# An earlier slot for the work beside the second attention, an fp32r spread and bound, and ScalarE for the shift

## The chip, the cores and the metric

The kernel runs on one NeuronCore of a Trainium2 chip. The metric is the device time of one launch in microseconds. Before the change three runs took 754.5, 755.46 and 758.34 us, with a median of 755.46 us.

## The reference

The input `x` has the shape (2, 1024, 128). Four sublayers follow one another, each as `x = x + layernorm(f(layernorm(x)))`:

```python
x = x + _layernorm(_L0_attn_ref(_layernorm(x), ...))   # 16 heads of 8, causal, softmax, projection
x = x + _layernorm(_L0_ffn_ref(_layernorm(x), ...))    # silu(x wg) * (x wu) @ wd, hidden 384
x = x + _layernorm(_L1_attn_ref(_layernorm(x), ...))   # 16 heads of 8, not causal, masked weights
x = x + _layernorm(_L1_ffn_ref(_layernorm(x), ...))    # 16 experts, each token uses 4, plus 2 shared experts
```

The last sublayer computes `y = silu(x gate_e) * (x up_e) @ down_e` for every expert, and sums them with the weights that the router gives to each token. The router takes the best two of four groups, then the best four experts in them, and divides the weights by their sum.

## The kernel before

**Four attentions in a row.** Each layer has an attention per batch element: instance 0 and 1 are the causal layer (72 chunks each), 2 and 3 the second layer (128 chunks each). A chunk is one `scores` step on TensorE (PE: two heads, 128 keys by 512 queries), one exponential of 128x1024 on ScalarE (ACT), in the causal layer a mask of its diagonal blocks on GpSimd (POOL), and one `values` step on PE (probabilities times V). Nine chunks (16 in the second layer) make a pair of heads; VectorE (DVE) then copies the pair's result out of PSUM (`evacuate`, the copy to `o_all`), and PE's first `values` of the next pair waits for that copy. Scores run two chunks ahead of the exponential, `values` two chunks behind it in the causal layer.

**What runs beside them.** Work of other stages is woven into an attention by generators. `yield k` says: go on after chunk k of this attention. PE and ACT use the chunk number as it is, DVE turns it by `pair_at` into the pair ahead of whose copy the work goes. An engine works its instructions in order, so work that stands ahead of a copy holds that copy up. Beside the second attention (instance 1) run for batch 0: the division by the softmax sums and the output projection (`project`, `PROJECT[1]`), the residual and norms (`residual_and_norm`), the transposes (`TURN[1]`), the feed-forward of six items (`feed_forward`, `ITEMS_AT[1]`), again residual and norm, and at last `prepare(2, PREP[2])`: the transposes, the matmuls for q, k and v of instance 2, the split of q and k in three bf16 parts, and the bound. The division needs sums that are stored by DMA from `o_all` (POOL's `store_heads`).

**The norm** needs 1/sqrt(var + eps): either one power on POOL, or on DVE a bit trick and three Newton steps (13 small operations).

**The bound.** A row of the score matrix is shifted by an upper bound of its size, so that the exponential can't overflow: `selk` (the largest |k| of each row, spread to heads) times `absq` (|q|) on PE in fp32; DVE negates it into `shT`, takes the largest (`flag_sq`), and reads a flag that says whether the bound is tight enough (the exact maximum otherwise). `shift_ready` then lets SyncE store `shT` by DMA into the augmented queries `qaug`, and the first `scores` of an attention that isn't chained to the one before (instances 0 and 2) waits for that DMA. POOL splits k at the same time (`split_k`) as DVE splits q.

**The experts.** After the attentions 72 items run (four chunks of 512 tokens by 18 experts). An item is six matmuls for gate and up, three for down, and for the 16 routed experts a `spread_comb`: the column `pick` of an expert, as 128x128 bf16 weights, times `combT`, the routing weights of the tokens in three bf16 parts. The product spreads an expert's weight over all partitions; DVE multiplies it in. The second batch's last norm and routing (`last_chain`, `route(1)`) run on DVE between items, and all that is left of them is worked off in one go at item 51.

Of the kernel before, what the change touches and what calls it, by code (L numbers as in the profile page):

```python
# [16 lines left out]
P = 128  # L17
# [126 lines left out]
def build(nc, x_in, attn0_w, attn1_w, attn1_m, rows_in, consts_in, ffn_in, moe_in, router_in, pick_in, out):  # L144
    ctx = ExitStack()
    with ctx:
# [31 lines left out]
        def at(name, shape, dt, offset):  # L178
# [23 lines left out]
                                          for i, n in enumerate(("q32", "k32", "absq", "rest_q", "rest_k")))  # L202
        xnT = at("xnT", [P, N], F32, XNT_AT)
# [28 lines left out]
        pick = sb("pick", [P, E, P], BF16)  # L232
        combT = sb("combT", [P, B, N], BF16)
# [25 lines left out]
        selk = sb("selk", [P, H])  # L259
# [17 lines left out]
        comb_parts = denT[:, 0:TB * PARTS * E].rearrange("p (t x) -> p t x", t=TB)  # L277
        comb_rest = denT[:, TB * PARTS * E:TB * PARTS * E + TE].rearrange("p (t e) -> p t e", t=TB)
        comb_bf = denT[:, TB * PARTS * E + TE:TB * PARTS * E + TE + TE // 2].bitcast(BF16).rearrange("p (t e) -> p t e", t=TB)
# [45 lines left out]
        def _(sp):  # L325
# [51 lines left out]
            sp.dma_start(pick[:, :, :].bitcast(U16), pick_in).then_inc(sem("pick_loaded"), 16)  # L377
# [23 lines left out]
        def _(pool):  # L401
# [72 lines left out]
            nc.gpsimd.memset(combT[:, :, :].rearrange("p b n -> p (b n)").bitcast(F32), 0.0).then_inc(sem("comb_init"), 1)  # L474
# [24 lines left out]
        def _(act):  # L499
# [12 lines left out]

            def take_v(i, h):
# [6 lines left out]
            def prepare(i, k):  # L520
# [24 lines left out]
                if i in (0, 2):  # L545

                    for part, count in enumerate((1, 3, 4)):
# [3 lines left out]
                        load_q(act, 0, part)  # L551

# [120 lines left out]
        def _(dve):  # L673
# [63 lines left out]
            def residual_and_norm(stage, b, k, i, by_power=(False, False), statistics=True):  # L737
# [52 lines left out]
            def prepare(i, k, on):  # L790
# [9 lines left out]
                nc.vector.tensor_scalar(selk[:, :], sel, kmax[:, 0:1], None, ALU.mult).then_inc(sem("selk_ready", i), 1)  # L800
# [14 lines left out]
                nc.vector.tensor_scalar(shT[:, :], banks(BOUND, 2)[0:H, :], -1.0, None, ALU.mult)  # L815
# [142 lines left out]
            def route(b):  # L958
# [81 lines left out]
                src = comb  # L1040
                for i in range(PARTS):
                    yield
                    step(nc.vector.tensor_copy(comb_bf, src))
                    step(nc.vector.tensor_copy(comb_parts[:, :, i * E:(i + 1) * E], comb_bf))
                    if i + 1 < PARTS:
                        step(nc.vector.tensor_tensor(comb_rest, src, comb_bf, ALU.subtract))
                        src = comb_rest
                dve.sem_inc(sem("routed"), 1)

            def comb_out_of_bank(b):  # L1050
                for h in range(NH2):
                    dve.wait_ge(sem("comb_ps"), NH2 * b + h + 1)
                    nc.vector.tensor_copy(combT[0:PARTS * E, b, h * HALF:(h + 1) * HALF], ps[0:PARTS * E, (5, 6)[h], :]).then_inc(sem("combT_ready"), 1)
# [24 lines left out]
            def beside(i):  # L1078
# [5 lines left out]
                yield from residual_and_norm("attn1", b, ITEMS_AT[i] + UP_SLOTS[i][5] + 7, i, (power, True), statistics=False)  # L1084
# [541 lines left out]
```

## Time and profile before

| | |
|---|---|
| median of three runs | 755.46 us |
| the profiled execution | 752.99 us |
| its span (first to last instruction) | 751.2 us |
| PE busy | 636.5 us (85%) |
| ACT busy | 503.3 us (67%) |
| DVE busy | 394.1 us (52%) |
| POOL busy | 239.9 us (32%) |
| mean granted TensorE clock | 0.947 |

The profiled execution is 2.47 us under the median of the runs, and 1.79 us of it lie outside the span. A share of busy time is a mean over stages: the first 35 us are one chain of DVE and POOL, attentions are paced by PE or ACT, and the experts by PE. PE is the engine in most of the chain that ended last (52% of the span), but a gain in one stage is read from what ends its waits.

### The profile page before, as it was taken

The page shows a single profiled execution, that of the slowest core. Times are in us where ns is not written, and L with a number is a line of the kernel's source. Part 1 is how long each engine was busy: PE and PEld are TensorE (multiplying, and loading weights), DVE is VectorE, ACT ScalarE, POOL GpSimd, SP SyncE. Part 2 cuts the span into 40 slices and gives each one's busy share as a digit, 9 for nine tenths or more (in the row PEclk, how much of TensorE's full clock was granted, in tenths as well). Part 3 has the DMA queues.
Part 4 walks back from the last instruction along what each step waited for, and adds up shares of the span by engine and source line. Part 5 has one row for each costly group of instructions (what it writes and reads, how often), then busy time and mean ns, then how long its engine had stood idle before and what let it go on. Part 6 is the DMA issues. An engine that isn't in the chain of part 4 may idle for free.

```text
span 751.2 us, 11841 instructions
## 1 busy us (share of the span) xinstructions
PE 636.5 (85%) x4356; PEld 276.3 (37%) x4356; DVE 394.1 (52%) x950; ACT 503.3 (67%) x615; POOL 239.9 (32%) x267
## 2 busy tenths in 40 slices
PE   3399899789986578998988879799999999699994
PEld 2123333224433111331221213121167677467772
DVE  2851411674756752444240553920069977977573
ACT  3298799577662479678889968989954554334552
POOL 5442634222134010221200013240045754346563
PEclk9689999999997799999999989999999999989997
DMA  4240013300002410000001660000010000000000
GB/s 152 65 135 3 1 44 94 93 1 2 1 1 56 127 44 1 1 1 0 1 19 26 166 205 5 1 1 1 1 56 1 1 1 1 0 15 14 2 15 14
DMA packets 18580, 25.67 MB, mean 34 GB/s; under 512 B 3224, under 2 KB 10264, under 8 KB 18520
## 3 DMA queue, kind: packets, MB, share of 16 engines
q1 hardware_dynamic: 17016, 21.59, 10.0%
q0 software_dynamic: 640, 2.10, 1.1%
q10 hardware_dynamic: 864, 1.20, 0.6%
q8 instruction: 36, 0.59, 0.3%
q14 instruction: 24, 0.20, 0.1%
HBM read 6.91 MB, written 1.05 MB: 11 GB/s over the span
## 4 chain that ended last, share of the span: by engine, by line
PE 52%; issue 20%; DVE 11%; ACT 10%; POOL 4%; DMA 1%; DVEq 0%; POOLq 0%; ACTq 0%
PE ps L1327 17%; ACT prob L598 10%; PE ps L1302 10%; PE ps L1360 4%; PE ps L1362 4%; PE ps L1361 4%; PE ps L1398 2%; PE ps L1401 2%; PE ps L1399 2%; PE ps L1405 2%; DVE h L917 1%; PE ps L1255 1%; PE ps L1224 1%; DVE h L884 1%; POOL h_lo L426 1%
## 5 line engine op out<-in xcount | busy, mean ns | idle before, releaser
L598 ACT ACTIVATE prob<-ps 128x1024 f32<-128x1024 f32 x400 | 382.8, 1027 | 88.1 <-PE ps L1302 87.0
L1327 PE MATMUL ps<-prob,v_cur 128*32 128x256 f32 (+2 forms) x2304 | 242.4, 488 | 33.8 <-issue 31.7
L1302 PE MATMUL ps<-qaug,kaug 64*128 64x512 bf16 (+3 forms) x896 | 157.8, 375 | 38.2 <-ACT prob L598 17.5
L426 POOL TENSOR_TENSOR h_lo<-h,h_hi 128x512 fp32r<-128x512 f32 x78 | 102.9, 1320 | 129.3 <-ACT h_hi L617 84.5
L1302 PEld LDWEIGHTS ps<-qaug,kaug 64*128 64x128 bf16 x896 | 38.3, 94 | 226.9 <-ACT prob L598 160.8
L842 DVE COPY o_all<-ps 128x512 f32<-128x512 f32 x32 | 22.1, 691 | 147.6 <-PE ps L1327 147.4
L446 POOL TENSOR_SCALAR_AFFINE_SELECT prob<-prob 128x256 f32<-128x256 f32 x128 | 55.0, 449 | 135.5 <-ACT prob L598 134.3
L610 ACT ACTIVATE gate_act<-ps 128x512 f32<-128x512 f32 x72 | 43.1, 599 | 76.4 <-PE ps L1362 76.3
L1327 PEld LDWEIGHTS ps<-prob,v_cur 128*32 128x32 f32 x2304 | 52.1, 109 | 108.7 <-issue 93.7
L1360 PE MATMUL ps<-xT_hi,moe_hi 128*128 128x512 f32 x144 | 69.6, 483 | 5.0 <-DVE h L884 4.6
L917 DVE TENSOR_TENSOR h<-gate_act,ps 128x512 f32<-128x512 f32 x72 | 49.3, 686 | 24.8 <-PE ps L1362 21.1
L617 ACT ACTIVATE h_hi<-h 128x512 fp32r<-128x512 f32 x72 | 45.1, 626 | 22.4 <-DVE h L884 19.3
L1362 PE MATMUL ps<-xT_hi,moe_lo 128*128 128x512 f32 x144 | 57.9, 402 | 0.0
L1361 PE MATMUL ps<-xT_lo,moe_hi 128*128 128x512 f32 x144 | 57.3, 398 | 0.0
L884 DVE TENSOR_TENSOR h<-h,ps 128x512 f32<-128x512 f32 x64 | 44.0, 688 | 15.3 <-PE ps L1405 14.0
L407 POOL TENSOR_TENSOR ln<-ln,minus_half 128x8 f32<-128x8 f32 x14 | 23.0, 1644 | 78.9 <-DVE ln L695 78.7
L1360 PEld LDWEIGHTS ps<-xT_hi,moe_hi 128*128 128x128 f32 x144 | 28.4, 197 | 12.5 <-DVE h L884 4.5
L321 POOL DMA_DIRECT2D denT<-o_all x8 | 5.3, 656 | 86.3 <-issue 86.0
L1401 PE MATMUL ps<-h_lo,moe_hi 128*128 128x512 f32 x72 | 30.6, 425 | 1.5 <-POOL h_lo L426 1.4
L433 POOL TENSOR_TENSOR moe_lo<-moe_raw,moe_hi 128x384 fp32r<-128x384 f32 x18 | 19.5, 1116 | 36.2 <-DVE moe_hi L956 36.2
L1362 PEld LDWEIGHTS ps<-xT_hi,moe_lo 128*128 128x128 f32 x144 | 27.7, 192 | 6.6
L1361 PEld LDWEIGHTS ps<-xT_lo,moe_hi 128*128 128x128 f32 x144 | 27.8, 193 | 5.1
(169 smaller groups left out, 688.0 us busy)
## 6 DMA issues: line engine op xcount, KB each, us to landing
kaug<-kpart SPq DMA_DIRECT2D x48, 96.0 KB
qaug<-qpart SPq DMA_DIRECT2D x48, 96.0 KB
moe_raw<-in_moe SPq DMA_DIRECT2D x18, 192.0 KB, 3.9
ctxT<-o_all SPq DMA_DIRECT2D x8, 256.0 KB, 3.5
denT<-o_all POOLq DMA_DIRECT2D x8, 256.0 KB, 4.6
kaug<-kpart SPq DMA_DIRECT2D x24, 64.0 KB
x<-in_x SPq DMA_DIRECT2D x2, 512.0 KB, 6.0
out<-x SPq DMA_DIRECT2D x4, 256.0 KB, 2.3
```

The source lines that it names most:

```text
L426: nc.gpsimd.tensor_tensor(h_lo[:, r, :], h_32[:, r, :], h_hi[:, r, :].bitcast(F32), ALU.subtract)\
L446: nc.gpsimd.affine_select(out=blk, in_=blk, pattern=[[0, 2], [1, P]], compare_op=ALU.is_ge, fill=0.0, base=0, channel_multiplier=-1)\
L598: nc.scalar.activation(prob[:, g % RING, :, :], ps[:, 2 * (g % SB):2 * (g % SB) + 2, :], ACT.Exp, scale=SCALE[LAYER[i]]).then_inc(sem("exp ...
L617: nc.scalar.activation(h_hi[:, r, :], h_32[:, r, :], ACT.Copy).then_inc(sem("hi"), 1)
L884: nc.vector.tensor_tensor(h_32[:, r, :], h_32[:, r, :], ps[:, bank, :], ALU.mult).then_inc(sem("h"), 1)
L917: nc.vector.tensor_tensor(h_32[:, r, :], gate_act[:, r, :], ps[:, UPS[m % 2], :], ALU.mult)\
L1302: last = nc.tensor.matmul(ps[:, buf + a, col:col + count], kaug[half, p, kt * P:(kt + 1) * P], qaug[half, p, first:first + count], start=T ...
L1327: last = nc.tensor.matmul(ps[j:j + VW, O_BANK, col:col + count], v_cur[:, (PAIRS * i + p) % 3, kt, a, :], prob[:, (BASE[i] + p * n + chunk ...
L1360: nc.tensor.matmul(out, l_hi, r_hi, start=start, stop=False)
L1361: nc.tensor.matmul(out, l_hi, r_lo, start=False, stop=False)
L1362: return nc.tensor.matmul(out, l_lo, r_hi, start=False, stop=stop)
L1401: nc.tensor.matmul(ps[:, DOWN, :], w_hi, h_lo[:, r, :], start=False, stop=stop).then_inc(sem("down"), 1)
```

## The change

A table of chunk numbers moves work beside the second attention forward: the projection from chunks 14 and 18 to 11 and 15, the transposes from 38 and 40 to 30 and 32, the feed-forward from 43 to 35, and `prepare(2)` from 84 (behind the last chunk, 71) to 65. The norm ahead of `prepare(2)` no longer waits for the end of the attention and takes Newton steps on DVE instead of POOL's power. `selk`, `absq`, `pick` and `combT` become fp32r, with two parts of the routing weights instead of three; `pick` is one column per expert, repeated by a stride of zero. For instances 0 and 2 ACT takes |q| (ahead of the copy of q) and the negated shift, which DVE did. The clearing of `combT` on POOL is cut in four, between masks.

```diff
-PROJECT = {1: (14, 18), 2: (6, 10), 3: (13, 17)}
-TURN = {1: (38, 40), 2: (32, 34), 3: (38, 40)}
-ITEMS_AT = {1: 43, 2: 38}
-PREP = {1: 25, 2: 84, 3: 84}
+PROJECT = {1: (11, 15), 2: (6, 10), 3: (13, 17)}
+TURN = {1: (30, 32), 2: (32, 34), 3: (38, 40)}
+ITEMS_AT = {1: 35, 2: 38}
+PREP = {1: 25, 2: 65, 3: 84}
...
-        pick = sb("pick", [P, E, P], BF16)
-        combT = sb("combT", [P, B, N], BF16)
+        pick = sb("pick", [P, E])
+        pick_r = sb("pick_r", [P, E], F32R)
+        combT = sb("combT", [P, B, N], F32R)
...
             def beside_first():
+                for b in range(B):
+                    for h in range(NH2):
+                        yield 2 + 4 * (2 * b + h)
+                        nc.gpsimd.memset(combT[:, b, h * HALF:(h + 1) * HALF].bitcast(F32), 0.0).then_inc(sem("comb_init"), 1)
...
-                yield PREP[2]
-                inverse_deviation()
+                yield PREP[2] + 6
                 split_k(2)
...
+            def take_q(i, bank, h):
+
+                half = slice(h * HALF, (h + 1) * HALF)
+                act.wait_ge(sem("q_ps", i), h + 1)
+                if not CHAINED[i - 1]:
+                    nc.scalar.activation(absq_r[:, half], ps[:, bank, :], ACT.Abs).then_inc(sem("absq_ready", i), 1)
+                nc.scalar.activation(q32[:, half], ps[:, bank, :], ACT.Copy).then_inc(sem("q_taken", i), 1)
...
                         load_q(act, 0, part)
+                        if part == 0:
+                            act.wait_ge(sem("bound_ps", i), 1)
+                            nc.scalar.activation(shT[:, :], banks(BOUND, 2)[0:H, :], ACT.Copy, scale=-1.0).then_inc(sem("shift_copied"), 1)
...
-                yield pair_at(i, k + 5)
+                one, two, three = (3, 6, 10) if i == 1 else (5, 9, 14)
+                yield pair_at(i, k + one)
                 add_scaled(b * TB)
-                yield pair_at(i, k + 9)
+                yield pair_at(i, k + two)
                 moments(x[:, b * TB:(b + 1) * TB, :])
-                if by_power[1] and i == 1:
-                    yield PAIRS
                 inverse_deviation(by_power[1])
-                yield pair_at(i, k + 14)
+                yield pair_at(i, k + three)
...
-                nc.vector.scalar_tensor_tensor(absq[:, :], q32[:, :], -1.0, q32[:, :], ALU.mult, ALU.max).then_inc(sem("absq_ready", i), 1)
+                if CHAINED[i - 1]:
+                    nc.vector.scalar_tensor_tensor(absq_r[:, :], q32[:, :], -1.0, q32[:, :], ALU.mult, ALU.max).then_inc(sem("absq_ready", i), 1)
...
-                nc.vector.tensor_scalar(shT[:, :], banks(BOUND, 2)[0:H, :], -1.0, None, ALU.mult)
+                if CHAINED[i - 1]:
+                    nc.vector.tensor_scalar(shT[:, :], banks(BOUND, 2)[0:H, :], -1.0, None, ALU.mult)
+                else:
+                    dve.wait_ge(sem("shift_copied"), i // 2 + 1)
...
-                src = comb
-                for i in range(PARTS):
-                    yield
-                    step(nc.vector.tensor_copy(comb_bf, src))
-                    step(nc.vector.tensor_copy(comb_parts[:, :, i * E:(i + 1) * E], comb_bf))
-                    if i + 1 < PARTS:
-                        step(nc.vector.tensor_tensor(comb_rest, src, comb_bf, ALU.subtract))
-                        src = comb_rest
+                yield
+                step(nc.vector.tensor_copy(comb_parts[:, :, 0:E].bitcast(F32R), comb))
+                step(nc.vector.tensor_tensor(comb_parts[:, :, E:2 * E].bitcast(F32R), comb, comb_parts[:, :, 0:E], ALU.subtract))
...
-                yield from residual_and_norm("attn1", b, ITEMS_AT[i] + UP_SLOTS[i][5] + 7, i, (power, True), statistics=False)
+                yield from residual_and_norm("attn1", b, ITEMS_AT[i] + UP_SLOTS[i][5] + 7, i, (power, power), statistics=False)
...
-                    last = nc.tensor.matmul(ps[0:H, BOUND + c, :], selk[:, :], absq[:, c * HALF:(c + 1) * HALF], start=True, stop=True)
+                    last = nc.tensor.matmul(ps[0:H, BOUND + c, :], selk[:, :], absq_r[:, c * HALF:(c + 1) * HALF], start=True, stop=True)
...
-                nc.tensor.matmul(ps[:, bank, :], pick[:, n - ES, :], combT[:, c // NH2, c % NH2 * HALF:(c % NH2 + 1) * HALF],
+                nc.tensor.matmul(ps[:, bank, :], pick_r[:, n - ES:n - ES + 1].to_broadcast([P, P]), combT[:, c // NH2, c % NH2 * HALF:(c % NH2 + 1) * HALF],
```

Where instructions now stand is shown at three places; the line numbers of the changed kernel are higher by some 12 to 16. First DVE at the start of the second attention, before the change: `denT` holds the softmax sums, `ctxT` the unscaled result of batch 0, and the copy to `o_all` is that of pair 0.

```order
L864 RECIPROCAL denT<-denT 128x512
L865 TENSOR_TENSOR ctxT<-ctxT,denT 128x512
L842 COPY o_all<-ps 128x512
L832 COPY v_cur<-v_all 128x128
L864 RECIPROCAL denT<-denT 128x512
L865 TENSOR_TENSOR ctxT<-ctxT,denT 128x512
```

The same place with the change:

```order
L880 RECIPROCAL denT<-denT 128x512
L881 TENSOR_TENSOR ctxT<-ctxT,denT 128x512
L880 RECIPROCAL denT<-denT 128x512
L881 TENSOR_TENSOR ctxT<-ctxT,denT 128x512
L858 COPY o_all<-ps 128x512
L848 COPY v_cur<-v_all 128x128
```

Both halves of the division now stand ahead of pair 0's copy. Next PE at the end of the second attention, before (`xnT,aw` are the matmuls for k and q, `aw,xnT` those for v, `consts,xn` the transposes):

```order
L1327 MATMUL ps<-prob,v_cur 32x256 x16
L1327 MATMUL ps<-prob,v_cur 32x128 x2
L1327 MATMUL ps<-prob,v_cur 32x256 x2
L1327 MATMUL ps<-prob,v_cur 32x128 x2
L1224 MATMUL ps<-consts,xn 128x128 x8
L1255 MATMUL ps<-xnT,aw 128x512 x2
L1262 MATMUL ps<-xnT,aw 128x512 x2
L1270 MATMUL ps<-aw,xnT 128x128 x8
L1280 MATMUL ps<-absq,selk 16x512 x2
```

The same place with the change:

```order
L1340 MATMUL ps<-prob,v_cur 32x256 x4
L1268 MATMUL ps<-xnT,aw 128x512
L1340 MATMUL ps<-prob,v_cur 32x256 x4
L1268 MATMUL ps<-xnT,aw 128x512
L1340 MATMUL ps<-prob,v_cur 32x256 x4
L1275 MATMUL ps<-xnT,aw 128x512
L1340 MATMUL ps<-prob,v_cur 32x256 x4
L1340 MATMUL ps<-prob,v_cur 32x128 x2
L1340 MATMUL ps<-prob,v_cur 32x256 x2
L1340 MATMUL ps<-prob,v_cur 32x128 x2
L1275 MATMUL ps<-xnT,aw 128x512
L1283 MATMUL ps<-aw,xnT 128x128 x8
```

Three of the four matmuls for k and q, and the transposes above these rows, stand between the last `values`; the second for q and those for v stay behind them. Last DVE at the end of the second attention, before:

```order
L798 CAST kpart<-k_54 128x1024
L799 TENSOR_REDUCE kmax<-k_54 128x1
L800 TENSOR_SCALAR selk<-consts,kmax 128x16
L802 CAST qpart<-q_53 128x1024
L803 SCALAR_TENSOR_TENSOR absq<-q_53 128x1024
L806 TENSOR_TENSOR rest_q<-q_53,qpart 128x1024
L808 CAST qpart<-rest_q 128x1024
L810 TENSOR_TENSOR qpart<-rest_q,qpart 128x1024
L815 TENSOR_SCALAR shT<-ps 16x1024
L816 TENSOR_REDUCE flag_sq<-ps 16x1
```

The same place with the change:

```order
L810 CAST kpart<-k_54 128x1024
L811 TENSOR_REDUCE kmax<-k_54 128x1
L812 TENSOR_SCALAR selk<-consts,kmax 128x16
L814 CAST qpart<-q_53 128x1024
L858 COPY o_all<-ps 128x512
L819 TENSOR_TENSOR rest_q<-q_53,qpart 128x1024
L821 CAST qpart<-rest_q 128x1024
L823 TENSOR_TENSOR qpart<-rest_q,qpart 128x1024
L832 TENSOR_REDUCE flag_sq<-ps 16x1
```

`absq` and `shT` are gone from DVE, and the copy of the last pair stands between the casts of q.

## Rows read from the trace of the kernel before

**Rows 1.** Busy time of each engine in the second attention.
```profile
core 0: us, PE busy (x) PEld busy (x) DVE busy (x) ACT busy (x) POOL busy (x), PEclk, DMA share, GB/s
119.80:223.70 103.90, 91.36 (x932) 36.25 (x932) 61.01 (x179) 74.32 (x81) 27.80 (x66) 0.95 0.12 35
```
**Rows 2.** Timeline of ACT, gap: start, length, instruction, idle before and its releaser.
```profile
220.56 3.09 ACT L598 ACTIVATE prob<-ps 128x1024 f32<-128x1024 f32 x3 [0.53 <-PE ps L1302]
236.52 0.60 ACT L511 ACTIVATE q<-ps 128x512 f32<-128x512 f32 x1 [0.26 <-PE ps L1262]
252.68 4.69 ACT L598 ACTIVATE prob<-ps 128x1024 f32<-128x1024 f32 x5 [13.78 <-PE ps L1302]
```
**Rows 3.** Timeline of PE in the gap, the two matmuls for q.
```profile
234.60 1.88 PE L1262 MATMUL ps<-xnT,aw 128*128 128x512 f32 x4
```
**Rows 4.** Timeline of DVE in the gap.
```profile
235.43 0.69 DVE L798 CAST kpart<-k 128x1024 bf16<-128x1024 f32 x1 [4.93 <-ACT k L511]
...
238.88 2.05 DVE L803 SCALAR_TENSOR_TENSOR absq<-q 128x1024 f32<-128x1024 f32 x1
240.86 3.14 DVE L806 TENSOR_TENSOR rest_q<-q,qpart 128x1024 f32<-128x1024 f32 x1
...
246.02 1.21 DVE L815 TENSOR_SCALAR shT<-ps 16x1024 bf16<-16x1024 f32 x1
```
**Rows 5.** Timeline of POOL in the gap, the last step of k's split.
```profile
239.94 2.98 POOL L416 TENSOR_TENSOR kpart<-rest_k,kpart 128x1024 bf16<-128x1024 f32 x1
```
**Rows 6.** Timeline of DVE in the first third of the second attention.
```profile
130.81 3.35 DVE L864 RECIPROCAL denT<-denT 128x512 f32<-128x512 f32 x1 [7.60 <-DMA denT<-o_all]
...
134.81 0.68 DVE L842 COPY o_all<-ps 128x512 f32<-128x512 f32 x1
...
135.54 3.35 DVE L864 RECIPROCAL denT<-denT 128x512 f32<-128x512 f32 x1
...
146.30 0.69 DVE L870 TENSOR_TENSOR xn<-ps,rows 128x512 f32<-128x512 f32 x1 [4.03 <-PE ps L1369]
...
152.01 0.69 DVE L842 COPY o_all<-ps 128x512 f32<-128x512 f32 x1
...
152.75 1.22 DVE L727 TENSOR_TENSOR x<-x,ln 128x1024 f32<-128x1024 f32 x1
154.00 2.33 DVE L730 SCALAR_TENSOR_TENSOR x<-xn,ln,x 128x128 f32<-128x128 f32 x8
```
**Rows 7.** Timeline of PE in the second attention, its three longest waits.
```profile
135.60 1.08 PE L1327 MATMUL ps<-prob,v_cur 128*32 128x256 f32 x8 [2.95 <-issue]
...
152.80 1.08 PE L1327 MATMUL ps<-prob,v_cur 128*32 128x256 f32 x8 [5.17 <-issue]
...
217.34 1.08 PE L1327 MATMUL ps<-prob,v_cur 128*32 128x256 f32 x8 [1.91 <-issue]
```
**Rows 8.** Timeline of DVE in the first 35 us.
```profile
23.16 3.13 DVE L806 TENSOR_TENSOR rest_q<-q,qpart 128x1024 f32<-128x1024 f32 x1
```
**Rows 9.** Timeline of PE in attention three, the bound of instance 3.
```profile
384.17 1.88 PE L1280 MATMUL ps<-absq,selk 128*16 128x512 f32 x4
```
**Rows 10.** Timeline of DVE at item 51: first and last of eight.
```profile
654.16 0.23 DVE L1043 CAST denT<-ctxT 128x128 bf16<-128x128 f32 x1
...
656.12 0.23 DVE L1044 CAST denT<-denT 128x128 f32<-128x128 bf16 x1
```
**Rows 11.** Timeline of PE at item 51, the transposes of the routing weights.
```profile
656.47 1.05 PE L1468 MATMUL ps<-consts,denT 128*48 128x128 f32 x8 [3.79 <-DVEq L1048]
```
**Rows 12.** Weight loads of the experts, shapes apart: shapes, count, busy us, mean ns, idle.
```profile
L1398 PEld LDWEIGHTS ps<-h_hi,moe_hi 128*128 128x128 f32 x72 | 13.8, 192 | 3.2 <-ACT h_hi L617 0.4
...
L1405 PEld LDWEIGHTS ps<-combT,pick 128*128 128x128 bf16 x64 | 6.2, 97 | 14.6 <-issue 12.9 <-DVE combT L1053 1.2
```
**Rows 13.** Timeline of PE among the experts, two fp32r matmuls in a row.
```profile
701.13 0.39 PE L1361 MATMUL ps<-xT_lo,moe_hi 128*128 128x512 f32 x1
701.36 0.39 PE L1362 MATMUL ps<-xT_hi,moe_lo 128*128 128x512 f32 x1
```

More of the change, by code:

```diff
@@ L202, in build @@
                                           for i, n in enumerate(("q32", "k32", "absq", "rest_q", "rest_k")))
+        absq_r = at("absq_r", [P, N], F32R, WORK_AT + 2 * N * 4)
         xnT = at("xnT", [P, N], F32, XNT_AT)
@@ L258, in build @@
         minus_half = sb("minus_half", [P, TB])
-        selk = sb("selk", [P, H])
+        selk = sb("selk", [P, H], F32R)
         flag_sq = sb("flag_sq", [32, 2, 32])
@@ L276, in build @@
         run = denT[:, RUN_AT:RUN_AT + 2 * TB * (PAD + E)].rearrange("p (n t e) -> p n t e", n=2, t=TB)
[L277 to L279 removed]
+        comb_parts = denT[:, 0:2 * TE].rearrange("p (t x) -> p t x", t=TB)
         block = ctx.enter_context(nc.Block())
@@ L376, in _ @@
             by_parts(0)
-            sp.dma_start(pick[:, :, :].bitcast(U16), pick_in).then_inc(sem("pick_loaded"), 16)
+            sp.dma_start(pick[:, :], pick_in).then_inc(sem("pick_loaded"), 16)
             by_groups(1)
@@ L473, in _ @@
             split_k(0)
-            nc.gpsimd.memset(combT[:, :, :].rearrange("p b n -> p (b n)").bitcast(F32), 0.0).then_inc(sem("comb_init"), 1)
             masks(0, beside_first())
@@ L534, in prepare @@
                 yield 0
-                take(i, "q", q32, 6, 0)
+                take_q(i, 6, 0)
                 yield 0
-                take(i, "q", q32, 7, 1)
+                take_q(i, 7, 1)
                 yield 0
@@ L1052, in comb_out_of_bank @@
                     dve.wait_ge(sem("comb_ps"), NH2 * b + h + 1)
-                    nc.vector.tensor_copy(combT[0:PARTS * E, b, h * HALF:(h + 1) * HALF], ps[0:PARTS * E, (5, 6)[h], :]).then_inc(sem("combT_ready"), 1)
+                    nc.vector.tensor_copy(combT[0:2 * E, b, h * HALF:(h + 1) * HALF], ps[0:2 * E, (5, 6)[h], :]).then_inc(sem("combT_ready"), 1)
             def beside_first():
@@ L1100, in beside_last @@
                 split_weights(6, 12)
+                dve.wait_ge(sem("pick_loaded"), 16)
+                nc.vector.tensor_copy(pick_r[:, :], pick[:, :])
                 yield pair_at(3, COMB_AT + 2)
-                dve.wait_ge(sem("comb_init"), 1)
+                dve.wait_ge(sem("comb_init"), 2 * B)
                 comb_out_of_bank(0)
@@ L1273, in prepare @@
                 yield k + BOUND_AT
-                pe.wait_ge(sem("absq_ready", i), 1)
-                pe.wait_ge(sem("selk_ready", i), 1)
+                pe.wait_ge(sem("absq_ready", i), 1 if CHAINED[i - 1] else NH2)
+                pe.wait_ge(sem("selk_ready"), i + 1)
                 pe.wait_ge(sem("v_taken", i), NH2)
@@ L1467, in transpose_comb @@
                 for t in range(TC):
-                    last = nc.tensor.transpose(ps[0:PARTS * E, (5, 6)[h], t * P:(t + 1) * P], comb_parts[:, h * TC + t, :], ident)
+                    last = nc.tensor.transpose(ps[0:2 * E, (5, 6)[h], t * P:(t + 1) * P], comb_parts[:, h * TC + t, :], ident)
                 last.then_inc(sem("comb_ps"), 1)
@@ L1533, in _ @@
             pe.wait_ge(sem("combT_ready"), NH2)
-            pe.wait_ge(sem("pick_loaded"), 16)
             side = last_chain()
@@ L1584, in layouts @@
         np.tile(lt_g, (P, 1))], axis=1)
-    row_e = np.arange(P)[:, None, None]
-    pick = np.where((row_e < PARTS * E) & (row_e % E == np.arange(E)[None, :, None]), 0x3F80, 0) * np.ones((1, 1, P), np.int64)
-    pick = pick.astype(np.uint16)
+    row_e = np.arange(P)[:, None]
+    pick = ((row_e < 2 * E) & (row_e % E == np.arange(E)[None, :])).astype(np.float32)
     ffn = np.stack([f["L0_ffn_w_gate"].T, f["L0_ffn_w_up"].T,
```

2 lines of the change are left out of this document (1 added, 1 removed).

## The prediction

> **What bounds the kernel now.** I read the stretches first, then the waits in the second attention and behind it. In the second attention PE is busy 91.36 of 103.90 us [rows 1]: PE sets its pace, and what it loses are waits at the ends of pairs, of which the three longest are 2.95, 5.17 and 1.91 us [rows 7]. Behind it comes a hole: the last exponential ends at 220.56 + 3.09 = 223.65, the next starts at 252.68 [rows 2]. These 29.0 us are one chain: the last copy, power, norm, transposes, the matmuls for k, then DVE's split and bound from 235.43 on [rows 4], the shift by DMA, the first scores. The same last part stands in the first 35 us [rows 8]. Among the experts PE is bound by its own matmuls, 0.23 us from start to start [rows 13], but for one wait of 3.79 us at item 51 [rows 11].
>
> **The gap, 29.0 us now.** With prepare(2) at chunk 65, the norm, the transposes and three of the four matmuls for k and q are done when the attention ends. The last score goes out when the exponential of chunk 69 ends; behind it PE has two `values` and the two matmuls for k. A matmul for q takes 1.88 / 2 = 0.94 us [rows 3], those for k have the same shape, and a `values` of eight matmuls about 0.6 us; so the second k is out some 3.2 us after exponential 69, two exponentials of 0.94 us (4.69 / 5, [rows 2]) end 1.9 us after it, and with ACT's copy of 0.60 (one for q is in [rows 2]) DVE's cast of k can start 2.0 us behind the last exponential. It starts at 235.43 now, 11.8 us behind it [rows 4].
>
> From that cast (0) I count on. DVE is at the cast of q after 238.88 - 0.6 - 235.43 = 2.9 us. But the second q matmul is still behind the last `values` (until some 2.2), takes 0.94, and ACT then needs |q| and the copy, 0.6 each: q is there at 4.3, where it now is at 236.52 + 0.60 - 235.43 = 1.7 and waits for nobody. That is a new wait of 1.4 us, and POOL gets ahead in it. DVE and POOL take turns in such passes: the last step of k's split begins at 239.94 while absq runs to 240.93, and ends at 242.92, 1.99 us of its own; rest_q lasts 3.14 and ends 1.1 us behind it [rows 4, 5], where a pass over 1024 columns alone takes 1.21 (shT, [rows 4]). Now POOL's last step would start at about 4.0 and hold q's cast until 6.0. Then: cast 0.6, the last pair's copy 0.7 (it has moved in here), rest_q 1.2, cast 0.7, the third part 1.2: 10.3. Now shT starts at 246.02 - 235.43 = 10.6; absq's removal is nearly used up by the two new waits. What goes is shT's 1.21 us: ACT does it, behind three DMA issues, at about 8 to 9.5, beside rest_q and its casts; without that cover the 1.2 us come back. From shT's end to the next exponential are 252.68 - 247.23 = 5.45 us, unchanged. Sum 15.75, and with the 2.0 in front 17.8 us instead of 29.0: **-11.2 us**. If q's cast gets ahead of POOL's step, 1.6 us less; if PE runs at the low clock there, or SyncE is late (its store of the last pair now waits for that copy, and stands ahead of k's loads), 2 us more.
>
> **The second attention, longer.** DVE works in order, and the new slots put more ahead of two copies for which PE waits.
> - Pair 0: the division waits for the DMA until 130.81 in both. Now the copy follows the first half (134.81), and the second reciprocal comes behind it. With the change the second half, 3.35 plus a product of 0.7, goes first: the copy moves to 138.9 and PE's restart from 135.60 to 139.7 [rows 6, 7]: +4.1.
> - Pair 1: the second half's projection comes three chunks earlier, 3 x 0.94 = 2.8. Its bias add then is at 146.30 + 4.1 - 2.8 = 147.6. From it to pair 1's copy are 152.01 - 146.30 = 5.7 us, and add_scaled (1.22 + 2.33, 3.6 with its gaps), which now comes behind the copy, comes ahead of it: 156.9 instead of 152.01 [rows 6]. PE restarts at 157.7 instead of 152.80 [rows 7]: 4.9 us late in all, of which 0.8 are new.
> - Then eight chunks fewer stand ahead of the feed-forward and eight more behind it, the same sum. The copy of pair 4 falls behind the sum of the feed-forward (two copies of 0.69, of which PE sees some 1.2). The wait of 1.91 us at 217.34 moves one pair ahead, to pair 5; the Newton steps and the norm (5.7 - 0.7, and some 2.3 for eight products as in add_scaled: 7.3 us) fit in the 9 x 0.94 = 8.5 us to the next pair. I take +1.7 for both; if that fit fails, 2 us more.
> - Eight transposes, 1.05 us [rows 11], move ahead of the last exponential: +1.1. After each wait PE's eight small matmuls last 1.08 us instead of about 0.6 [rows 7], the lower clock: +0.5 for longer waits.
>
> Sum **+8.3 us**, from +1.1 (only the transposes) to +12.
>
> **The start.** absq goes to ACT, where it is hidden: the copies of q are done before DVE has finished with k. rest_q then takes absq's place, ahead of POOL's last step instead of behind it. That step (1.99) follows, and the casts behind it; rest_q now ends at 23.16 + 3.13 = 26.3 [rows 8], then come 0.7 and 1.2. New: rest_q until 23.3, POOL until 25.3, 0.7 and 1.2. That is 1.0 to 1.25 less, and shT's 1.21: **-2.4 us**. If POOL keeps its turn it is 1.2, if the cast does not mind POOL 2.9.
>
> **The bound.** Two fp32 matmuls take 1.88 us [rows 9], two in fp32r 2 x 0.23 [rows 13]: 1.4 us for instances 1 and 3 each, in which PE holds up exponentials. I take **-2.0** for both, from 0.5 to -2.8. For instances 0 and 2 it is hidden by DVE's split.
>
> **The routing weights.** At item 51 PE waits for eight DVE steps from 654.16 to 656.35 [rows 10]. Two remain, 0.23 + 0.29 and a gap: **-1.65**; 0 if another wait follows, 3 if PE's clock stays up.
>
> **The spread, 0.** Its matmul keeps 512 columns. Its weight load grows from 97 to 192 ns [rows 12], but fp32r matmuls with loads of 192 ns follow each other at 0.23 us [rows 13], so the load lies beside the matmul before. If the difference showed it would be 64 x 0.095 = 6.1 us. The Trainium skill speaks against the cover: by "TensorE: Matmul & The Clock Gate" (The mechanism) a weight load overlaps matmuls in flight only in another row group, and these use all rows; by that rule the spacing of rows 13 would be load plus stream, and the trace doesn't agree.
> The clearing of combT in four pieces lies between masks, 0; at half a pass of 1.45 us or less for each, up to 2 us if masks wait.
>
> **Sum.** +8.3 - 11.2 - 2.4 - 2.0 - 1.65 = -8.95 us, on the profiled execution of 752.99 us (span 751.2, 1.79 around it): 744.0. That execution is 2.47 us under the median of the runs, so I forecast 755.46 - 8.95 = 746.5 us.
>
> **Rivals.**
> - The attention does not get longer, only its transposes count (+1.1): PE has other work while copies are late. Then 739.3. For it: nothing but that waits of 2.95 and 5.17 are there anyway; against it: `values` of the next pair is next on PE, and scores stand behind it.
> - No gain: the gap loses only 9 (low clock, late q), the attention grows by 11, the start gives 1.2, the bound 0.5, item 51 1.65: -1.35, 754.1. For it: PE's clock in the hole, and two new waits at q.
> - The spread's load shows, as by the skill's rule above: 746.5 + 6.1 = 752.6. For it: those loads show 12.9 us of idle "issue" time ahead of them [rows 12]; against: rows 13.
> - Slower: the spread with a repeated column runs at the fp32 rate, 0.94 us [rows 3] instead of 0.23: 64 x 0.71 = 45 us, 792. It decides from (8.95 + 3.8) / 64 = 0.2 us for each spread, about one whole load of 192 ns. Against it: every other fp32r matmul here runs at 0.23.
>
> **Chances.** Forecast 0.55 (741 to 751), longer attention left out 0.13, no gain 0.15, load shows 0.09, slower 0.08. A difference of 0.5% (3.8 us) is about what can be told from none. Faster by more: 0.52 of the forecast, 0.13, and 0.05 of the others: 0.70; within: 0.21; slower: 0.09. The range is 738 to 755 us.
>
> **What would show it.** Right: the hole between exponentials 17 to 19 us; the cast of q behind POOL's last step; PE's restarts at the first two pairs some 4 and 5 us later than 135.60 and 152.80, counted from the attention's start; rest_q at the start about 1.2 us long behind a short wait; two routing steps instead of eight; spreads 0.23 us apart from their neighbours. Wrong: a hole over 22 us, a second attention not longer than 106 us or longer than 116, or items of the experts longer by 0.1 us or more.

## Result and profile after

The changed kernel takes 750.05 us (median of 20 runs, 745.29 to 754.56) against 754.95 us of the kernel before beside it (20 runs): a ratio of 0.9929, with a 95% interval of 0.9913 to 0.9946. The forecast was 746.5 us, in a range of 738 to 755: the time is in the range, but of the 8.95 us that the sum promised, 4.9 came.

The profiled execution took 750.0 us, its span 748.3. First its stretches (columns as in [rows 1]): the first attention, the second, the hole behind it, and the third and fourth together.

```profile
33.36:117.79 84.43, 77.66 (x834) 26.15 (x836) 28.35 (x64) 73.03 (x81) 36.38 (x69) 0.94 0.14 38
117.79:230.68 112.89, 92.33 (x926) 37.52 (x920) 66.70 (x200) 75.23 (x83) 26.94 (x66) 0.94 0.12 32
230.68:252.83 22.15, 9.14 (x66) 4.06 (x64) 15.10 (x18) 5.47 (x10) 7.50 (x7) 0.74 0.36 90
252.83:545.00 292.17, 256.50 (x1702) 66.76 (x1700) 114.17 (x307) 251.73 (x275) 43.55 (x35) 0.97 0.12 35
```

In the kernel before, cut at the same exponentials, the attentions and the hole are 84.16, 103.84 and 29.03 us, and its first exponential starts at 35.65. PE has one more us of work in the second attention, which is nine us longer: the rest is waits. In the table a minus sign is time saved.

| stage | predicted | by the two traces |
|---|---|---|
| up to the first exponential | -2.4 | -2.3 |
| first attention | -1.0 (bound) | +0.3 |
| second attention | +8.3 | +9.05 |
| hole behind it | -11.2 | -6.9 |
| third and fourth attention | -1.0 (bound) | -1.3 |
| last exponential to the end | -1.65 | -1.86 |
| sum | -8.95 | -3.0 |

The two profiled executions differ by 3.0 us, the medians by 4.9. A stage scatters between profiles of kernels that are alike there: with the changed slots the second attention takes 111.4 to 115.5 us in six profiles (the changed kernel, twice, and the experiments on the store, the spread, |q| and the bound). So terms of a us or two are not told from a single pair of profiles.

**The hole.** Timeline of all engines, from the last exponentials of the second attention to the first of the third (answers to [rows 2 to 5]):

```profile
227.82 2.86 ACT L611 ACTIVATE prob<-ps 128x1024 f32<-128x1024 f32 x3
...
228.44 0.86 PE L1340 MATMUL ps<-prob,v_cur 128*32 128x128 f32 x12
230.12 1.13 PE L1268 MATMUL ps<-xnT,aw 128*128 128x512 f32 x2
...
231.17 0.64 PE L1340 MATMUL ps<-prob,v_cur 128*32 128x256 f32 x8
...
231.74 1.13 PE L1268 MATMUL ps<-xnT,aw 128*128 128x512 f32 x2
...
233.53 0.69 DVE L810 CAST kpart<-k 128x1024 bf16<-128x1024 f32 x1 [9.05 <-ACT k L513]
...
237.63 2.13 POOL L416 TENSOR_TENSOR kpart<-rest_k,kpart 128x1024 bf16<-128x1024 f32 x1
...
237.92 2.38 DVE L814 CAST qpart<-q 128x1024 bf16<-128x1024 f32 x1 [1.45 <-ACT q L521]
...
240.93 1.25 SPq L321 DMA_DIRECT2D ctxT<-o_all  x2
...
242.28 8.00 SPq L300 DMA_DIRECT2D kaug<-kpart  x6
...
242.80 1.23 DVE L823 TENSOR_TENSOR qpart<-rest_q,qpart 128x1024 bf16<-128x1024 f32 x1
...
248.20 0.55 DVE L848 COPY v_cur<-v_all 128x128 f32<-128x128 f32 x3 [2.15 <-issue]
...
250.33 0.53 SPq L337 DMA_DIRECT2D qaug<-shT  x1
...
252.18 1.03 PE L1315 MATMUL ps<-qaug,kaug 64*128 64x512 bf16 x4 [12.12 <-DMA qaug<-shT]
```

The shift waits for a queue, not for DVE: DVE has the flag read by 248.20 (its next copies start), but SyncE issues the shift at 250.33: until then its queue works off the store of the last pair (240.93, held until that pair's copy) and behind it the six loads of k. (A row of several transfers, as x6, also holds the queue's waits between them.) The kernel before had the store out long ahead, and this queue idle:

```profile
226.32 1.26 SPq L321 DMA_DIRECT2D ctxT<-o_all  x2
236.20 7.28 SPq L300 DMA_DIRECT2D kaug<-kpart  x6
250.15 0.53 SPq L337 DMA_DIRECT2D qaug<-shT  x1
```

**The first two pairs of the second attention**, DVE and then PE (answers to [rows 6, 7]):

```profile
129.98 3.35 DVE L880 RECIPROCAL denT<-denT 128x512 f32<-128x512 f32 x1 [8.79 <-DMA denT<-o_all]
...
133.97 3.35 DVE L880 RECIPROCAL denT<-denT 128x512 f32<-128x512 f32 x1
...
137.96 0.68 DVE L858 COPY o_all<-ps 128x512 f32<-128x512 f32 x1
...
147.03 0.69 DVE L886 TENSOR_TENSOR xn<-ps,rows 128x512 f32<-128x512 f32 x1 [4.47 <-PE ps L1382]
...
153.15 1.22 DVE L740 TENSOR_TENSOR x<-x,ln 128x1024 f32<-128x1024 f32 x1
154.41 2.19 DVE L743 SCALAR_TENSOR_TENSOR x<-xn,ln,x 128x128 f32<-128x128 f32 x8
156.64 0.69 DVE L858 COPY o_all<-ps 128x512 f32<-128x512 f32 x1
```

```profile
138.75 1.08 PE L1340 MATMUL ps<-prob,v_cur 128*32 128x256 f32 x8 [8.12 <-issue]
...
157.43 1.08 PE L1340 MATMUL ps<-prob,v_cur 128*32 128x256 f32 x8 [6.40 <-issue]
```

The two waits that were 2.95 and 5.17 us are 8.12 and 6.40 us. From the attention's own start (117.79; before 119.81) PE resumes at 20.96 instead of 15.79 and at 39.64 instead of 32.99. Over all profiles of this study the steps are a little smaller: in the seven with the projection at 11 and 15 PE resumes at 20.3 and 39.4 us on average, in the seven with it at 14 and 18 at 16.1 and 33.8.

**The start**, timeline of all engines (answers to [rows 8]): rest_q lasts 1.94 where it lasted 3.13 and ends at 23.3, POOL's step ends at 25.3 (both as the prediction had them), the cast beside that step lasts 2.49, and the shift lies on ACT beside rest_q's casts.

```profile
21.38 1.94 DVE L819 TENSOR_TENSOR rest_q<-q,qpart 128x1024 f32<-128x1024 f32 x1
22.32 2.98 POOL L416 TENSOR_TENSOR kpart<-rest_k,kpart 128x1024 bf16<-128x1024 f32 x1
23.32 1.01 ACT L564 ACTIVATE shT<-ps 16x1024 bf16<-16x1024 f32 x1 [2.22 <-DVE rest_q L819]
23.35 2.49 DVE L821 CAST qpart<-rest_q 128x1024 bf16<-128x1024 f32 x1
```

**Bound and spread**, timeline of PE (answers to [rows 9, 13]): the bound of instance 3, and a spread with its neighbours among the experts.

```profile
384.47 0.63 PE L1293 MATMUL ps<-absq_r,selk 128*16 128x512 f32 x2
...
701.96 0.39 PE L1414 MATMUL ps<-h_lo,moe_hi 128*128 128x512 f32 x1
702.19 0.39 PE L1418 MATMUL ps<-combT,pick_r 128*128 128x512 f32 x1
702.42 0.39 PE L1373 MATMUL ps<-xT_hi,moe_hi 128*128 128x512 f32 x1
```

**The routing weights at item 51**, timelines of DVE and PE (answers to [rows 10, 11]):

```profile
653.23 0.23 DVE L1057 CAST denT<-ctxT 128x128 fp32r<-128x128 f32 x1
653.50 0.29 DVE L1058 TENSOR_TENSOR denT<-ctxT,denT 128x128 fp32r<-128x128 f32 x1
...
653.90 1.52 PE L1481 MATMUL ps<-consts,denT 128*32 128x128 f32 x8 [2.75 <-DVEq L1059]
```

Two steps stand where eight stood, but PE's wait gets 1.04 us shorter (2.75 instead of 3.79) and not 1.65: it now begins 2.1 us ahead of the first step instead of 1.5. The transposes behind it last 1.52 us instead of 1.05.

### The profile page after: what moved, and what is told of

Read it like the earlier page. It is cut to its first block, busy times and chain, and to the rows that moved or that the text cites. A ratio compares the mean times of both kernels' runs of the same rounds, so it can differ in the third digit from the quotient of the medians.

```text
span 748.3 us, 11826 instructions
## 1 busy us (share of the span) xinstructions
PE 628.2 (84%) x4348; PEld 281.4 (38%) x4348; DVE 392.2 (52%) x946; ACT 506.6 (68%) x621; POOL 237.5 (32%) x269
## 3 DMA queue, kind: packets, MB, share of 16 engines
HBM read 6.40 MB, written 1.05 MB: 10 GB/s over the span
## 4 chain that ended last, share of the span: by engine, by line
PE 53%; issue 21%; ACT 10%; DVE 9%; POOL 3%; SPq 1%; DMA 1%; POOLq 0%; DVEq 0%; ACTq 0%
PE ps L1340 18%; ACT prob L611 10%; PE ps L1315 10%; PE ps L1373 4%; PE ps L1375 4%; PE ps L1374 4%; PE ps L1411 2%; PE ps L1414 2%; PE ps L1412 2%; PE ps L1418 2%; DVE h L933 1%; PE ps L1268 1%; DVE h L900 1%; PE ps L1237 1%; PE ps L1382 1%
## 5 line engine op out<-in xcount | busy, mean ns | idle before, releaser
L1373 PE MATMUL ps<-xT_hi,moe_hi 128*128 128x512 f32 x144 | 58.0, 403 | 5.5 <-DVE h L900 4.8
L407 POOL TENSOR_TENSOR ln<-ln,minus_half 128x8 f32<-128x8 f32 x13 | 21.4, 1646 | 79.0 <-DVE ln L708 78.8
```

The lines of the kernel that those rows point to most:

```text
L1373: nc.tensor.matmul(out, l_hi, r_hi, start=start, stop=False)
```

## Experiments

The theory: the four parts at the side (start, bound, routing weights, spread) give the gain, and the new slots give none, because two repairable things stand in them in the changed kernel: SyncE's order in the hole, and the second reciprocal ahead of pair 0's copy. The rival: the slots give most of the gain, as the prediction had it.

### The old slots with all the rest, and the slots alone

The first kernel is the changed one with the old chunk numbers (and the old spacing of the norm's steps and POOL's power for the last norm, as before); the second is the kernel before with the new ones of these three only.

```diff
-PROJECT = {1: (11, 15), 2: (6, 10), 3: (13, 17)}
-TURN = {1: (30, 32), 2: (32, 34), 3: (38, 40)}
-ITEMS_AT = {1: 35, 2: 38}
-PREP = {1: 25, 2: 65, 3: 84}
+PROJECT = {1: (14, 18), 2: (6, 10), 3: (13, 17)}
+TURN = {1: (38, 40), 2: (32, 34), 3: (38, 40)}
+ITEMS_AT = {1: 43, 2: 38}
+PREP = {1: 25, 2: 84, 3: 84}
```

> The changed kernel with the old chunk numbers beside the second attention (projection 14 and 18, transposes 38 and 40, feed-forward 43, prepare(2) behind the attention, POOL's power there); fp32r, ScalarE's shift and |q|, and two routing parts stay. Theory A (the new slots cost: the attention is 9.05 us longer, the hole only 4.6 us shorter than it would be with the old slots): attention about 104 us from first exponential to last, hole about 26.7 us, total 745.6 to 748 us, faster than the changed kernel. Theory B (the new slots carry the gain): 752 us or more.

Measured: 745.93 us, ratio 0.9876 (0.9857 to 0.9896). Second attention 105.7 us, hole 27.2 us.

> The kernel before with only the new chunk numbers and the Newton steps ahead of prepare(2). Theory A: attention 113 us, hole 24 to 25 us, total 757 to 760 us, slower than before. Theory B: 748 to 751 us.

Measured: 758.33 us, ratio 1.0040 (1.0027 to 1.0053). Second attention 114.0 us, hole 22.6 us.

Both ways the slots cost 3 to 4 us: with them the changed kernel is 4.1 us slower than without, and alone they make the kernel before slower. The hole gives back 5.1 (first pair) and 6.5 us (second), the attention takes 7.2 and 10.1. Two things show beside it. With the old slots the rest of the change shortens the hole too, from 29.03 to 27.2 us. And with the slots alone SyncE's queue is not late: the shift goes out level with DVE's next copies (254.06 and 254.12), as DVE still has |q| and the shift to do.

### SyncE's store behind the loads of k

```diff
+                if i:
+                    store_heads(sp, i - 1, 0, ctxT, sem("ctx_stored"))
                 sp.wait_ge(sem("shift_ready"), i + 1)
...
-            store_heads(sp, 1, 0, ctxT, sem("ctx_stored"))
             sp.wait_ge(sem("scores_ready"), BASE[2])
```

> The changed kernel, but SyncE stores the second attention's result behind the loads of k for the third attention instead of ahead of them. Theory A (the shift's DMA waits behind SyncE's queue, which stands until the last pair's copy): the shift goes out some 2.2 us earlier, hole about 20 us instead of 22.1, total about 748 us. Theory B (the hole is long because of the low TensorE clock and the late q): hole stays at 22 us, total 750 us; the later store may cost up to 1 us in the third attention.

Measured: 746.23 us, ratio 0.9883 (0.9868 to 0.9898), 3.8 us under the changed kernel. The hole is 19.5 us instead of 22.15, which is 2.65 us of it; the rest is not in the hole. Timeline of SyncE's queue in it, and of DVE where it is past the flag:

```profile
235.41 6.01 SPq L300 DMA_DIRECT2D kaug<-kpart  x6
242.03 1.24 SPq L321 DMA_DIRECT2D ctxT<-o_all  x2
248.73 0.55 SPq L337 DMA_DIRECT2D qaug<-shT  x1
```

```profile
248.79 0.55 DVE L849 COPY v_cur<-v_all 128x128 f32<-128x128 f32 x3 [1.64 <-issue]
```

The loads now run while DVE still splits q, the store follows them, and the shift goes out with the flag (248.73 and 248.79), where it was 2.1 us behind it. The six issues are also shorter one by one. By line 300 in these stretches (duration in ns, least, median and most; first and last start), first in the changed kernel and then here:

```profile
L300 SPq DMA_DIRECT2D kaug<-kpart x6: 592/1294/1806, 242.3 to 248.7; - x6
L300 SPq DMA_DIRECT2D kaug<-kpart x6: 534/574/592, 235.4 to 240.9; - x6
```

Added up they are 7.8 and 3.4 us (before the change 3.5), so both the order and the length of an issue behind the store made the shift late.

### The projection at chunks 14 and 18, and both repairs

```diff
-PROJECT = {1: (11, 15), 2: (6, 10), 3: (13, 17)}
+PROJECT = {1: (14, 18), 2: (6, 10), 3: (13, 17)}
```

> The changed kernel with the projection back at chunks 14 and 18, all else as changed. Theory A (the second reciprocal ahead of the first pair's copy costs 4 to 5 us, add_scaled ahead of the second pair's copy 1 to 3 us): PE's first restart is back at 15.8 us after the attention's first exponential (20.96 in the changed kernel), the attention gets 3 to 6 us shorter, total 744 to 747 us. Theory B (PE has enough other work, so the waits only move): attention within 1.5 us of 112.9 us, total 749 to 751 us.

Measured: 743.77 us, ratio 0.9855 (0.9839 to 0.9872), 6.3 us under the changed kernel. The attention is 108.8 us instead of 112.9. Timeline of all engines at pair 0:

```profile
134.24 0.68 DVE L858 COPY o_all<-ps 128x512 f32<-128x512 f32 x1
...
134.97 3.34 DVE L880 RECIPROCAL denT<-denT 128x512 f32<-128x512 f32 x1
135.02 1.08 PE L1340 MATMUL ps<-prob,v_cur 128*32 128x256 f32 x8 [3.60 <-issue]
```

The copy stands ahead of the second reciprocal again, and PE waits 3.60 us instead of 8.12. Of the 6.3 us, 4.1 are in the attention. All other slots, the feed-forward at 35 and prepare(2) at 65 among them, are the new ones: three chunks of the projection carried the loss. With the edit of SyncE's order on top:

> The changed kernel with the projection at 14 and 18 and SyncE's store behind the loads of k. Theory A (the two costs are independent): attention about 109 us, hole about 19.5 us, total 740 to 742.5 us. Theory B (one wait hides the other): no better than 743.5 us.

Measured: 741.67 us, ratio 0.9829 (0.9814 to 0.9844); attention 107.3 us, hole 19.8 us. The two repairs add up but for 1.7 us (3.8 + 6.3 = 10.1 against 8.4).

### prepare(2) two chunks earlier still

On top of both repairs:

```diff
-PREP = {1: 25, 2: 65, 3: 84}
+PREP = {1: 25, 2: 63, 3: 84}
...
-                yield PREP[2] + 6
+                yield PREP[2] + 8
```

> The kernel with both repairs (SyncE's store behind the loads of k, projection at chunks 14 and 18; 741.7 us) with prepare(2) at chunk 63 instead of 65, POOL's split left where it stood. Theory A (the k cast of the hole waits for k's matmuls, which alternate with the last values; it starts 2.85 us behind the last exponential): both matmuls for k and one for q are done two chunks earlier, the k cast starts 1 us or less behind the last exponential and q is there early, so that the hole falls from 19.8 to 17 to 18 us and the time to 739 to 740.5 us. Theory B (the norm, not the slot, sets when prepare can begin): the transposes then hold PE up at chunk 63 while they wait for the norm, the second attention grows by 1 to 3 us and the time stays at 741.5 to 744 us.

Measured: 739.48 us, ratio 0.9801 (0.9788 to 0.9814), the fastest kernel of the study. The hole is 16.2 us, the attention 109.1 us. Timeline of all engines:

```profile
225.80 1.02 ACT L612 ACTIVATE prob<-ps 128x1024 f32<-128x1024 f32 x1
225.93 0.69 DVE L811 CAST kpart<-k 128x1024 bf16<-128x1024 f32 x1 [6.41 <-ACT k L514]
...
240.44 0.56 SPq L337 DMA_DIRECT2D qaug<-shT  x1
240.50 0.55 DVE L849 COPY v_cur<-v_all 128x128 f32<-128x128 f32 x3 [2.02 <-issue]
```

The cast of k starts 0.9 us ahead of the last exponential's end (226.82) instead of 2.85 behind it. The hole goes down by 3.6 us, as the first theory had it, and the attention up by 1.8. That is not the wait for the norm of the second theory: the norm's last product ends at 216.43, and the first transposes start at 217.02 with no wait on PE. It lies in the last pair, which takes 12.0 us where it takes 10.33 in all eleven profiles with prepare(2) at 65: the two pieces of k's matmuls, 1.06 us each, now stand ahead of the last exponentials.

### |q| and the shift back on DVE

```diff
-                if CHAINED[i - 1]:
+                if True:
...
-                if CHAINED[i - 1]:
-                    nc.vector.tensor_scalar(shT[:, :], banks(BOUND, 2)[0:H, :], -1.0, None, ALU.mult)
-                else:
-                    dve.wait_ge(sem("shift_copied"), i // 2 + 1)
+                nc.vector.tensor_scalar(shT[:, :], banks(BOUND, 2)[0:H, :], -1.0, None, ALU.mult)
```

ACT's two instructions for them, |q| ahead of the copy of q and the negated shift, go.

> The changed kernel with |q| and the negated shift of instances 0 and 2 back on DVE. Theory A (at the start they are the path, at the hole SyncE's queue is): first exponential about 2.3 us later, at 35.7 us; hole within 0.7 us of 22.1; total about 752 us. Theory B (DVE is the path at both): first exponential 2.3 us later and hole 24.5 to 25.5 us, total 754 to 755 us.

Measured: 751.95 us, ratio 0.9970 (0.9950 to 0.9991), 1.9 us over the changed kernel. The first exponential starts at 35.15 instead of 33.36, which is about the whole difference; over all profiles it starts at 33.7 us on average in the eleven with |q| and the shift on ACT (32.87 to 34.23) and at 35.8 in the three without (35.15 to 36.56). The hole is 22.15 us in both. With the two passes DVE's next copies come 16.0 us behind the cast of k instead of 14.7, and the shift goes out level with them, at 254.05, as SyncE's loads of k end just then. So taking the passes off bought nothing in the hole while that queue is late; what they buy with the store moved was not tested.

### The bound in fp32 again, instances 1 and 3

```diff
-                    last = nc.tensor.matmul(ps[0:H, BOUND + c, :], selk[:, :], absq_r[:, c * HALF:(c + 1) * HALF], start=True, stop=True)
+                    last = nc.tensor.matmul(ps[0:H, BOUND + c, :], (selk_32 if CHAINED[i - 1] else selk)[:, :], (absq if CHAINED[i - 1] else absq_r)[:, c * HALF:(c + 1) * HALF], start=True, stop=True)
```

Done on the changed kernel, and again on the one with both repairs.

> The changed kernel with the bound of instances 1 and 3 back in fp32 (four slow matmuls instead of two). Theory A (PE waits anyway around it, and after the short bound the clock is low for some 3 us in the first attention): first attention within 0.8 us of the changed kernel's 84.4 us, total within 1 us of 750 us. Theory B (each bound is on the path for 1.2 to 1.4 us): first attention about 85.7 us, total 752 to 753 us.

Measured: 752.21 us, ratio 0.9967 (0.9955 to 0.9979), 2.2 us over the changed kernel; in its one profile the stretches around the two bounds did not decide between the theories.

> The kernel with both repairs (741.7 us) with the bound of instances 1 and 3 in fp32 again. Theory A (the bound's 1.2 us of PE each holds exponentials up): +1.5 to +2.5 us, 743.2 to 744.2 us. Theory B (the first attention gives its share back at a lower clock right behind the short bound): +0.5 to +1.2 us, 742.2 to 742.9 us.

Measured: 743.33 us, ratio 0.9855 (0.9839 to 0.9871), 1.7 us over 741.67. The two say 1.7 and 2.2 us for both bounds, where the sum had 2.0. That the traces of before and after show nothing of it in the first attention goes with the clock in the last section.

### The spread in three bf16 parts again

```diff
-        pick = sb("pick", [P, E])
-        pick_r = sb("pick_r", [P, E], F32R)
-        combT = sb("combT", [P, B, N], F32R)
+        pick = sb("pick", [P, E, P], BF16)
+        combT = sb("combT", [P, B, N], BF16)
```

With it come back the three casts of the routing weights and the 128x128 weights per expert; once on the changed kernel, once on the one with both repairs.

> The changed kernel with the old spread: bf16 weights of 128 columns, three bf16 parts of the routing weights, eight DVE steps. Theory A (the gain among the experts is the six DVE steps at item 51; the fp32r weight load is covered): PE's wait at item 51 is back near 3.8 us, total 1.0 to 2.5 us above the changed kernel, 751 to 752.5 us. Theory B (the larger weight load shows, 0.095 us for each of 64 spreads): 745 to 748 us, faster than the changed kernel.

Measured: 754.59 us (12 runs, 750.19 to 758.93), ratio 0.9994 (0.9973 to 1.0016), 4.5 us over the changed kernel. Its profiled execution, 750.19 us, is the fastest of them, and there the stretch from the start of the last exponential to the end is 205.1 us against 204.1; PE's wait at item 51 is back at 3.70 us.

> The kernel with both repairs (741.7 us) with the spread as before the change: routing weights in three bf16 parts, pick as 128x128 bf16. Theory A (the routing steps at item 51 alone): +1.0 to +1.8 us, 742.7 to 743.5 us, and the exponential-to-end stretch of the experts at 205 to 206 us instead of 204.0. Theory B (the fp32r spread saves more than its eight steps, as the +4.5 us of the same edit on the changed kernel would say): 745 to 747 us. Theory C (nothing): 741.2 to 742.2 us.

Measured: 744.10 us (741.76 to 748.12), ratio 0.9867 (0.9841 to 0.9893), 2.4 us over 741.67, with 205.1 us in that stretch against 204.0. So the edit is worth 2.4 to 4.5 us by the medians, of which 1.1 show at the experts. The remainder goes with the mean granted TensorE clock of the runs. Three of the twelve runs of the edit on the changed kernel had 0.944 to 0.947 and took 750.19 to 750.59 us, where seven runs of the changed kernel in that range took 749.1 to 751.71; the other nine had 0.932 to 0.941 and took 752.07 to 758.93. With both repairs it is the same: three runs at 0.951 to 0.953 took 741.76 to 743.4 us, three at 0.945 to 0.948 took 744.8 to 748.12. The kernel before has the same bf16 spread and had 0.940 to 0.947 in the twenty runs beside the first of these. So why the clock was lower in these runs stays open, and only the 1.1 us are shown to be the edit's.

### The changed kernel again

> The changed kernel once more beside these three, unaltered: 749 to 751 us if medians of different calls can be compared with each other to 1 us; 747 or less, or 753 or more, if they can't, and then only differences within one call count.

Measured: 751.50 us, ratio 0.9952 (0.9939 to 0.9965). Measured a second time the same kernel differs by 1.5 us, so steps below that, the second measurement of the bound among them, are not sharp.

## Why the prediction came out as it did

**The step that failed is the last one of the gap: "From shT's end to the next exponential are 5.45 us, unchanged."** The count up to there held: q is there 4.4 us behind the cast of k (predicted 4.3), its cast runs into POOL's last step (237.92 and 237.63), and the third part ends at 244.03 - 233.53 = 10.5 (predicted 10.3). From there to the next exponential it is 252.83 - 244.03 = 8.8 us. Of the 3.35 us more, 2.1 are SyncE's (248.20 to 250.33), as the experiment on its order shows: with the store behind the loads the shift is no longer behind the flag, and the whole stretch is 6.1 us. About 1.1 lie in the flag's reading, where DVE needs 4.1 us from the start of the reduce to its next copy, against 3.05 before (3.6 with the store moved); what slows it was not tested. The prediction had named SyncE's store as 2 us of risk and left them out of the sum. With six issues of 0.53 to 0.64 us, as before the change, the loads would have been out at about 246, ahead of the flag; behind the store they took up to 1.81 each. With 22.15 us the hole also met the prediction's own sign of being wrong, a hole over 22.

**The cast of k, 2.85 instead of 2.0 us behind the last exponential.** Exponential 69 ends at 228.8. Ahead of the last score PE still has twelve matmuls of `values` (228.44, 0.86), and the two matmuls for k take 1.06 us each from start to the next instead of 0.94; the second is out at 232.8, 4.0 us behind that exponential instead of 3.2. Moving them two chunks forward takes this out wholly (the kernel with prepare(2) at 63).

**The second attention, +9.05 instead of +8.3.** The mechanism held at the first two pairs: pair 0 cost 5.2 in these two traces, where the sums landed 12.2 us into the attention instead of 11.0, and 4.2 by the averages of seven profiles each (predicted 4.1); pair 1 brings the total to 6.65, by the averages to 5.6 (predicted 4.9). From the bias add to pair 1's copy it is 156.64 - 147.03 = 9.6 us, predicted 9.3. The later pairs, transposes and clock add up to 2.4 (predicted 3.3); these terms were not tested one by one. Two of the prediction's sums are off by 0.1 (its terms give 8.2 for the attention and 10.4 up to the third part), which changes nothing.

**So the sign of the largest part was wrong.** The sum had the slots at -2.9 (8.3 - 11.2); on the chip they cost 3 to 4. The total still fell inside the range, by luck, because the rest of the change gave more than the 6.05 us in the sum: the kernel with the old slots is 9.0 us under the kernel before. Of these the start is 1.9 (predicted 2.4), the bound 1.7 to 2.2 (2.0), routing weights and spread 2.4 to 4.5 (1.65), each by its own removal. Of the last only 1.1 show in the profiles, so the term for item 51 was too large by 0.5, and the rest goes with the runs' clock. Another 1.8 us are the shorter hole with the old slots, which the sum had not counted apart from the slots. What is then left of the 9.0, some 2 us, is not placed.

**The rivals.** "No gain", 754.1 us, named the right suspects, a hole that loses only 9 (it lost 6.9) and an attention that grows by 11 (9.05), but had the side parts too small. "The attention does not get longer" and "the spread at the fp32 rate" are refuted by the rows above. So is "the spread's load shows": the spread follows its neighbour after 702.19 - 701.96 = 0.23 us and the next matmul after another 0.23, though its load is twice as long:

```profile
L1418 PEld LDWEIGHTS ps<-combT,pick_r 128*128 128x128 f32 x64 | 12.3, 192 | 2.9 <-DVE combT L1064 1.3
```

This is the weight-load row of the changed kernel's experts, shapes apart (answer to [rows 12]). The rule of the Trainium skill that the prediction set against the cover, in "TensorE: Matmul & The Clock Gate" (The mechanism), does not hold for these rows. The same section also states that a load for the background weight buffer is pulled ahead of matmuls in flight, and that sentence agrees with 0.23 us.

The Trainium skill bears on the hole in one more place: by "SBUF — State Buffer" (Who interferes with whom) DVE's two-port casts, and its passes with two SBUF inputs against a GpSimd pass that reads SBUF, share one port pair, which the first to issue holds for its whole instruction. The trace agrees: q's cast, issued 0.29 us behind POOL's step, lasts 2.38 us, against 0.69 for the same shape alone (the cast of k).

## What to carry to other kernels

When work is moved into an earlier slot, list for every queue that it passes what now stands ahead of the last transfer on the path, the DMA issuer's too: a store that waits for a late copy holds up every load behind it, and the issues behind it can themselves take longer (here up to 1.81 us instead of 0.6). Moving that one store gave back 2.65 us of the hole. Move each slot by itself: of four numbers one (the projection, three chunks) carried the loss, because it put a second 3.35 us reciprocal ahead of a copy for which PE waits. With it put back the others cost nothing more (743.77 us against 745.93 with the old slots, with runs that overlap), and with the store moved as well they gain 4.3 us. A total inside its range can hide that the main part has the wrong sign, so measure the main part alone.

## What was not expected of the hardware

The same PE instructions around the bound of instance 1 ran at two clocks in two profiles. Windows of the changed kernel (columns as in [rows 1]; the clock is the third number from the end):

```profile
84.00:87.90 3.90, 2.13 (x24) 0.63 (x16) 0.00 (x0) 1.84 (x3) 3.36 (x6) 0.98 0.01 2
87.90:91.00 3.10, 3.10 (x23) 0.64 (x22) 2.84 (x5) 1.91 (x2) 0.77 (x2) 0.50 0.02 5
```

and of the one with both repairs:

```profile
84.00:88.00 4.00, 2.24 (x32) 0.76 (x30) 0.00 (x0) 2.85 (x3) 3.85 (x6) 1.00 0.01 2
88.00:91.00 3.00, 3.00 (x36) 0.89 (x30) 1.87 (x2) 1.54 (x2) 1.05 (x4) 1.00 0.02 5
```

In both PE stood idle for 1.8 us behind a mask ahead of the bound. In the first the granted clock then was 0.50, that is 1.2 of 2.4 GHz, for 3 us, and `values` took 1.08 us instead of 0.64: the 1.25 us that the fp32r bound saves there were gone again. Between chunks 42 and 60 of the first attention it is 21.93 us in the one and 20.50 in the other, and 21.24 in the kernel before. The ten profiles with the fp32r bound fall into two groups, five at 20.50 to 20.52 and five at 21.91 to 21.96; the four with the fp32 bound lie between them, at 21.22 to 21.26. All four with the fp32r bound and SyncE's store moved are in the faster group, though nothing of that edit runs there. What decides was not tested.

The six issues of the same loads of k take SyncE 3.4 to 3.5 us in the seven profiles where the store is not directly ahead of them, and 6.0 to 8.3 us in the seven where it is. From the first issue to the end of the last the core's DMA engines are busy for a share of 0.85 in the changed kernel (242.28 to 250.28) and of 0.23 with the store behind the loads (235.41 to 241.42). Whether that is the cause was not tested.

Time and mean granted clock go together from run to run of one kernel: of the twenty runs of the changed kernel the four fastest (745.29 to 747.16 us) had 0.948 to 0.953, the two slowest (754.38 and 754.56) 0.935.
